# Attention woven with weight expansion: the contexts' second half in two buffers, the queries' parts in one, one weight chunk in every woven step

## The chip, the cores and the metric

One core of a Trainium2 chip runs the whole program. The metric is the device time of one execution, in microseconds (us). The kernel before takes 1877.12 us (median of 3 runs, 1872.4 to 1878.45).

## What is computed

A decoder layer on x of 8 sequences, 256 tokens and 512 channels, in float32:

```python
q, k, v = x @ wq.T, x @ wk.T, x @ wv.T            # 32 query heads, 8 key/value heads of 128
s = (q . k) / sqrt(128), masked to j <= i and i - j < 64
x1 = layernorm(x + softmax(s) @ v @ wo.T)
Wg, Wu, Wd = NF4_CODE[codes] * absmax per 64      # 1792 x 512, 1792 x 512, 512 x 1792
out = layernorm(x1 + (silu(x1 @ Wg.T) * (x1 @ Wu.T)) @ Wd.T)
```

## The kernel before, in words

Every float32 product is made of three passes over two parts of each factor: HI (a copy to fp32r, made by ScalarE, ACT) and LO (the rest, made by VectorE, DVE, or by GpSimd, POOL). Five engines run programs of their own, written in this file in their final order, and meet at semaphores; the queue of SyncE (SP) issues all DMAs. Nothing is planned by a tool: an engine does what stands next in its program, or waits.

The stages are: values v of all tokens (L638, to 98 us); 32 products of q and k ahead of the attention; the woven stage; seven steps of attention alone; the feed-forward of 28 steps, 7 slices of hidden units by 4 blocks of tokens (L800, L819; 1390 to 1857 us); the last norms.

**Products.** q and k are made two heads at a time in a Strassen-Winograd scheme: 40 rounds of 7 products (`slot` 0 to 6, six matmuls each, L663) in three PSUM banks. ACT keeps some of the sums (`s_sb`, and C21 in `c_sb`), DVE adds others into `c_sb` (`combine`, L1112), SP stores them to `qk_scr`. Quadrants C11 and C22 share one of the three buffers of `c_sb` (`BUFFER`, L67), so DVE adds C22 only when C11 has been stored (L1109). `after(p)` on each engine is what follows product p: the split of a weight part for the next round (`split_w`), sums of weights (`sums_w`, `last_sum_w` on POOL).

**Steps.** A step n is a group of four query heads and one sequence (64 steps, STEPS). Steps 0 to 56 also hold 4 or 5 products each, 35 in 8 steps; they stand at five places (0 to 4) of a step, the same on every engine (`PLACED`, L91 to L94). PE's step n is: scores(n, 1) of the second pair of heads, place 0, `project_out(n-2, 0)`, place 1, `context(n-1)`, place 2, scores(n+1, 0), place 3, `project_out(n-2, 1)`, place 4, `turn_probs(n)` (eight transposes). Both halves of the projection go to one bank `Y`, so each waits for DVE's addition of the half before it (`y_added`, L720, `add_y` L1193).

ACT's step n is: `split_probs(n-1)`, `exps(n, 0)`, place 0, `exps(n, 1)`, place 1, `split_context(n-1)` for both halves (bp 0 and 1), place 2, four `pair_values`, place 3, four more, `pack`, `split_wo`, `split_qk(n+2)`, place 4. DVE's is: `split_probs(n-1)`, `softmax_max(n, 1)`, place 0, `add_y(n-2, 0)`, place 1, `split_context(n-1)`, place 2, `softmax_max(n+1, 0)`, place 3, `merge`, `add_y(n-2, 1)`, place 4, `take_bits`. POOL's is: `split_qk(n+1)`, place 0, `normalize(n, 0)`, place 1, `normalize(n, 1)`, places 2 and 3, `split_wo`, place 4, `scale`.

**Contexts.** `o_parts` holds the HI and LO parts of one context, of both halves of tokens. ACT may write half bp of context n-1 only when the projection of that half of context n-2 has been read (L955). For half 1 this is `project_out(n-2, 1)`, which stands on PE after scores(n+1, 0) and place 3 of the same step.

**Chunks.** The 84 chunks of the feed-forward's weights are expanded from their codes: ACT makes eight lines of values (`pair_values`, L915) and the bytes (`pack`), DVE the bits (`take_bits`, L1135) and three predicated copies (`merge`, L1149), POOL scales and splits (`scale`, three operations), SP loads codes and absmax and stores the parts (`park`). Chunks 0 to 34 (MID) are made in woven steps of which two in three hold one (`MID_STEPS`, L114: not where n % 3 is 1, nor 23 to 25, where the factors are switched to the second half of the tokens); the other 49 in the feed-forward.

**Queries.** `q_parts` has two buffers, as `k_parts` has. `qk_raw`, what is loaded for a step, has one: `load_qk(n+2)` waits until all parts of n+1 are made (L463).

## Time and profile before

| | us |
|---|---|
| median of 3 runs | 1877.12 |
| the profiled execution | 1876.96 |
| its span, first to last instruction | 1874.9 |
| PE busy in the span | 1648.5 (88%) |
| DVE busy | 1189.6 (63%) |
| ACT busy | 994.7 (53%) |
| POOL busy | 1002.6 (53%) |

The profile is of one execution. PE is TensorE's matmuls; a name as `L724` is a line of the kernel above, `ps` a PSUM bank. "Idle before" an instruction is the time in which its engine did nothing ahead of it, with what ended that; "issue" stands where the profile shows no releaser. Where a stretch is given by its steps, a step begins with ACT's first `pt_parts` copy of it.

### The profile page before, as it was taken

Reading aid. Unit: us, or ns where it says so; the run is one execution under the profiler, and the core shown is the slowest. Engines: PE = TensorE matmul, PEld = TensorE weight load, DVE = VectorE, ACT = ScalarE, POOL = GpSimd, SP = SyncE. Lnnn points to the kernel's source line nnn. Section 1 sums busy time; section 2 is a strip of 40 time slices with the busy share of each in tenths; the row PEclk is TensorE's granted clock in tenths of the full one; section 3 lists DMA queues with packets and bytes.
Section 4 is the critical chain, followed back from the end, with each engine's and each line's share of the span. In section 5 each row is a group of like instructions: output and inputs, shape, how many; then the busy total and the mean of one; then the engine's idle time right before and its main releaser. Section 6 shows DMA issues by size and latency. Waiting matters only on the chain.

```text
span 1874.9 us, 25777 instructions
## 1 busy us (share of the span) xinstructions
PE 1648.5 (88%) x7792; PEld 1354.1 (72%) x7792; DVE 1189.6 (63%) x2731; ACT 994.7 (53%) x2952; POOL 1002.6 (53%) x1038
## 2 busy tenths in 40 slices
PE   8988888888888988888788888878999999999997
PEld 6866666766766767666676667767878777887885
DVE  5425666666757756666656665765786766776635
ACT  4446565555546656556555555654644545544412
POOL 2347555655656656565655566664605544555513
PEclk9999999989999999999999999998999999999999
DMA  9965444434343644365343435343613234333302
GB/s 306 308 218 171 133 141 133 142 114 135 118 158 102 197 146 130 121 199 164 116 147 116 139 112 166 110 128 108 212 42 117 84 126 142 102 117 124 110 17 90
DMA packets 174169, 260.51 MB, mean 139 GB/s; under 512 B 15568, under 2 KB 132432, under 8 KB 174032
## 3 DMA queue, kind: packets, MB, share of 16 engines
q1 hardware_dynamic: 174032, 258.86, 42.5%
q8 instruction: 64, 1.05, 0.2%
q14 instruction: 73, 0.60, 0.1%
HBM read 169.67 MB, written 89.13 MB: 138 GB/s over the span
## 4 chain that ended last, share of the span: by engine, by line
PE 62%; DVE 11%; issue 8%; ACT 7%; DMA 6%; POOL 4%; SPq 1%; ACTq 0%; DVEq 0%; POOLq 0%
PE ps L724 18%; PE ps L663 17%; PE ps L800 9%; PE ps L819 5%; PE ps L711 4%; PE ps L678 4%; PE ps L638 4%; DMA code_sb_late<-codes 3%; DVE probs L1164 2%; ACT pair_value_late L915 2%; DVE pair_value_mid L1149 2%; DVE probs L1159 2%; ACT o_parts L830 1%; PE ps L680 1%; DVE c_sb L1077 1%
## 5 line engine op out<-in xcount | busy, mean ns | idle before, releaser
L663 PE MATMUL ps<-xc,wc 128*128 128x512 f32 x1680 | 456.4, 411 | 100.5 <-DVE c_sb L1077 55.9
L724 PE MATMUL ps<-wo_parts,o_parts 128*128 128x512 f32 x1536 | 400.7, 413 | 58.6 <-issue 58.5
L663 PEld LDWEIGHTS ps<-xc,wc 128*128 128x128 f32 x1680 | 314.6, 196 | 176.5 <-issue 82.7
L724 PEld LDWEIGHTS ps<-wo_parts,o_parts 128*128 128x128 f32 x1536 | 305.2, 201 | 135.3 <-issue 68.9
L800 PE MATMUL ps<-x_parts,ffn_w 128*128 128x512 f32 x1344 | 309.6, 389 | 0.0
L1074 DVE TENSOR_TENSOR o_parts<-ps,o_parts 128x512 fp32r<-128x512 f32 x128 | 88.2, 691 | 331.2 <-ACT o_parts L830 331.2
L800 PEld LDWEIGHTS ps<-x_parts,ffn_w 128*128 128x128 f32 x1344 | 252.2, 188 | 52.2
L942 ACT ACTIVATE probs<-probs,neg_max 128x128 f32<-128x128 f32 x512 | 199.2, 396 | 138.2 <-DVE neg_max L1169 138.0
L1373 POOL TENSOR_TENSOR hid<-hid_f,hid 128x512 fp32r<-128x512 f32 x56 | 101.6, 1836 | 252.9 <-ACT hid L830 252.9
L830 ACT ACTIVATE o_parts<-ps 128x512 fp32r<-128x512 f32 x128 | 75.5, 591 | 294.8 <-PE ps L724 284.3
L1373 POOL TENSOR_TENSOR wc<-w_raw,wc 128x256 fp32r<-128x256 f32 x120 | 88.3, 736 | 180.3 <-ACT wc L830 180.0
L1077 DVE TENSOR_TENSOR acc<-ps,acc 128x512 f32<-128x512 f32 x240 | 158.1, 680 | 31.5 <-PE ps L724 23.1
L915 ACT ACTIVATE pair_value_late<-code_bits_late 128x256 f32<-128x256 uint8 x392 | 125.5, 404 | 86.1 <-POOL w_split_late L1373 76.0
L1149 DVE COPY_PREDICATED pair_value_late<-code_bits_late,pair_value_late 128x1024 f32<-128x1024 uint8 x147 | 164.8, 1121 | 8.1 <-ACT pair_value_late L915 4.8
L819 PE MATMUL ps<-ffn_w,hid 128*128 128x512 f32 x672 | 159.3, 393 | 7.1 <-DVE acc L1077 7.1
L1373 POOL TENSOR_TENSOR q_parts<-qk_raw,q_parts 128x512 fp32r<-128x512 f32 x128 | 163.9, 1304 | 0.0
L678 PE MATMUL ps<-k_parts,q_parts 128*128 128x256 f32 x512 | 133.2, 337 | 31.1 <-DVE row_max L1164 31.1
L1373 POOL TENSOR_TENSOR wo_parts<-wo_raw,wo_parts 128x512 fp32r<-128x512 f32 x64 | 97.7, 1527 | 114.4 <-ACT wo_parts L830 114.4
L1373 POOL TENSOR_TENSOR probs<-probs,row_inv 128x512 f32<-128x512 f32 x128 | 137.0, 1071 | 36.1 <-DVE row_inv L1175 36.1
L819 PEld LDWEIGHTS ps<-ffn_w,hid 128*128 128x128 f32 x672 | 126.6, 189 | 36.8 <-issue 7.4
L1149 DVE COPY_PREDICATED pair_value_mid<-code_bits_mid,pair_value_mid 128x1024 f32<-128x1024 uint8 (+2 forms) x105 | 131.8, 1255 | 7.0 <-ACT pair_value_mid L915 3.8
L678 PEld LDWEIGHTS ps<-k_parts,q_parts 128*128 128x128 f32 x512 | 99.0, 193 | 41.0 <-issue 39.7
(81 smaller groups left out, 2696.5 us busy)
## 6 DMA issues: line engine op xcount, KB each, us to landing
qk_scr<-c_sb SPq DMA_DIRECT2D x160, 256.0 KB, 3.7
qk_raw<-qk_scr SPq DMA_DIRECT2D x64, 640.0 KB, 4.3
v_parts<-v_scr SPq DMA_DIRECT2D x192, 128.0 KB, 3.6
ffn_w<-ffn_parts SPq DMA_DIRECT2D x21, 1024.0 KB, 8.5
w_raw<-w_units SPq DMA_DIRECT2D x40, 512.0 KB, 4.9
v_scr<-v_stage SPq DMA_DIRECT2D x32, 512.0 KB, 4.6
wo_raw<-w_o SPq DMA_DIRECT2D x64, 256.0 KB, 4.7
ffn_parts<-w_split_late SPq DMA_DIRECT2D x49, 256.0 KB, 2.8
```

Of the source, the lines that this page charges most:

```text
L663: mm = nc.tensor.matmul(to, wc[:, slot, s, k, :], xc[:, slot, m, k, :], start=(slot in (0, 1, 3) and k == 0 and n == 0), stop=(k == 1 and ...
L678: nc.tensor.matmul(score[:, j, :, :], q_parts[n % 2][:, HI, c, j, :], k_parts[n % 2][:, :, ws:ws + P], start=True, stop=False)
L724: mm = nc.tensor.matmul(Y, o_parts[:, s, h, tt * P:(tt + 1) * P], wo_parts[:, (HQ * gq + h) % WO_RING, m, :], start=(h == 0 and k == 0), s ...
L800: mm = nc.tensor.matmul(GU[2 * c + kind], w[:, st_, i, col:col + P], xp[tb // 2][:, mv, k, (tb % 2) * 512:(tb % 2) * 512 + 512], start=(k ...
L819: mm = nc.tensor.matmul(DOWN[tt], hid[(s - 1) % 2][:, st_, c, tt * P:(tt + 1) * P], w[:, mv, 4 + c, :], start=(c == 0 and n == 0), stop=(c ...
L830: return nc.scalar.activation(dst, src, ACT.Copy)
L915: pair = nc.scalar.activation(ck.buffer("pair")[:, k, :], ck.buffer("bits")[:, 0, :], ACT.Copy, bias=base, scale=slope)
L942: e = nc.scalar.activation(at_, at_, ACT.Exp, bias=neg_max[:, c, j:j + 1], scale=SCALE, accum_out=row_sum[:, c, j:j + 1])
L1074: return nc.vector.tensor_tensor(dst, src, f32(hi), ALU.subtract)
L1077: return nc.vector.tensor_tensor(dst, a, b, ALU.add)
L1149: nc.vector.copy_predicated(view[:, :, 0, :], ck.buffer("bits")[:, level:level + 1, :].broadcast_to([P, 8 >> level, CW]), view[:, :, 1 << ...
L1373: return nc.gpsimd.tensor_tensor(dst, a, b, op)
```

## The change

- `o_parts` gets three places of one half each: half 0 always in place 0, half 1 of context n in place 1 or 2 by n % 2 (`o_half`). ACT waits, for half 1 of context n, for the projection of context n-2 instead of n-1.
- `q_parts` gets one buffer instead of two. ACT's and POOL's `split_qk` becomes `split_kq` (keys and the first pair of heads) at its old place on ACT and ahead of place 4 on POOL, one step earlier than there before, and `split_q(n+1, 1)` (the second pair) at the head of step n, each behind the scores that read what it overwrites.
- `c_sb` gets four buffers instead of three, one for each quadrant.
- `MID_STEPS` loses `n % 3 != 1`: 52 chunks lie in woven steps, one in each of steps 2 to 56 but 23 to 25, and 32 in the feed-forward (49 before).
- SP issues `load_wo` ahead of `load_qk`, and `mid_chunk` (park and absmax) at place 2 instead of 1.
- POOL splits each weight part one place later, `last_sum_w` follows slot 3, and `scale` of a chunk stands in the next step, behind place 0.

```diff
-MID_STEPS = [n_ for n_ in range(2, STEPS) if busy(n_) and n_ % 3 != 1 and not min(SWITCH_STEPS) <= n_ <= max(SWITCH_STEPS) + 1]
+MID_STEPS = [n_ for n_ in range(2, STEPS) if busy(n_) and not min(SWITCH_STEPS) <= n_ <= max(SWITCH_STEPS) + 1]
...
-                o_parts = sb("o_parts", [P, 2, HQ, N], F32R, st)
+                o_parts = sb("o_parts", [P, 3, 2, HQ, P], F32R, st)
...
+        def o_half(n, bp):
+            return o_parts[:, bp * (1 + n % 2), :, :, :]
...
# SP
                         if n in MID_STEPS[:-1]:
                             load_codes(MID_CHUNK[n] + 1)
+                        if n in WO_STEPS:
+                            load_wo(n + 2)
                         if n + 2 < STEPS:
                             load_qk(n + 2)
-                        if n in WO_STEPS:
-                            load_wo(n + 2)
+                    if place == 2:
                         if n in MID_STEPS:
                             mid_chunk(MID_CHUNK[n])
...
# ACT
+            def split_q(n, c):
+                if n > 0:
+                    act.wait_ge(scores_done, 2 * (n - 1) + c + 1)
+                copy(q_parts[:, HI, c, :, :].rearrange("p j (h q) -> p j h q", h=2),
+                     qk_raw[:, 2 * c:2 * c + 2, :].rearrange("p h (j q) -> p j h q", j=NB)).then_inc(qk_hi, 1)
...
                     act.wait_ge(ctx_done, 2 * n + bp + 1)
-                    if n > 0:
-                        act.wait_ge(y_done, 2 * (n - 1) + bp + 1)
+                    if n > bp:
+                        act.wait_ge(y_done, 2 * (n - 1 - bp) + bp + 1)
...
# DVE, combine
                 dve.wait_ge(s_copied, 3 * r + copies)
-                if quad == C22:
-                    dve.wait_ge(c_stored[C11], 16 * r + 16)
-                elif r > 0:
-                    dve.wait_ge(c_stored[C22 if quad == C11 else quad], 16 * r)
+                if r > 0:
+                    dve.wait_ge(c_stored[quad], 16 * r)
...
# POOL
             def after(p):
+                r, slot = divmod(p - 1, SLOTS)
+                if p > 0 and r + 1 < R and slot not in BY_DVE:
+                    split_w(r + 1, slot)
...
                 if n + 1 < STEPS:
-                    split_qk(n + 1)
+                    split_q(n + 1, 1)
                 placed(0)
+                if n - 1 in MID_STEPS:
+                    scale(MID_CHUNK[n - 1])
                 normalize(n, 0)
...
                     split_wo(*WO_STEPS[n])
+                if n + 2 < STEPS:
+                    split_kq(n + 2)
                 placed(4)
-                if n in MID_STEPS:
-                    scale(MID_CHUNK[n])
```

PE's and DVE's programs keep the order that they have, but for the `merge` and `take_bits` of 17 chunks that move from the feed-forward to woven steps on DVE. ACT in step 10, from `exps(10, 1)` on, before (a copy to `o_parts` is a half of a context, `wc` a weight part, `s_sb` a kept sum):

```order
L942 ACTIVATE probs,row_sum<-probs,neg_max 128x128 x4
L830 ACTIVATE wc<-w_raw 128x256
L830 ACTIVATE o_parts<-ps 128x2x4x64 x2
L830 ACTIVATE s_sb<-ps 128x512
L830 ACTIVATE wc<-w_raw 128x256 x2
L830 ACTIVATE wo_parts<-wo_raw 128x512
L830 ACTIVATE k_parts<-qk_raw 128x256
L830 ACTIVATE q_parts<-qk_raw 128x512 x2
```

And the same step in the changed kernel:

```order
L948 ACTIVATE probs,row_sum<-probs,neg_max 128x128 x4
L832 ACTIVATE wc<-w_raw 128x256
L832 ACTIVATE o_parts<-ps 128x2x4x64 x2
L832 ACTIVATE s_sb<-ps 128x512
L832 ACTIVATE wc<-w_raw 128x256
L917 ACTIVATE pair_value_mid<-code_bits_mid 128x256 x4
L832 ACTIVATE wc<-w_raw 128x256
L917 ACTIVATE pair_value_mid<-code_bits_mid 128x256 x4
L832 ACTIVATE code_u_mid<-code_sb_mid 128x256
L832 ACTIVATE wo_parts<-wo_raw 128x512
L832 ACTIVATE k_parts<-qk_raw 128x256
L832 ACTIVATE q_parts<-qk_raw 128x512
```

Step 10 now holds a chunk, as steps 9 and 11 did already, and one copy of the queries has left its end; it stands at the head of step 11.

POOL from the head of step 11 to its second normalizing, before (`probs<-probs,row_inv` is `normalize`):

```order
L1373 TENSOR_TENSOR k_parts<-qk_raw,k_parts 128x256
L1373 TENSOR_TENSOR q_parts<-qk_raw,q_parts 128x512 x2
L1373 TENSOR_TENSOR wc<-w_tmp,wc 128x256
L1373 TENSOR_TENSOR probs<-probs,row_inv 128x512
L1373 TENSOR_TENSOR wc<-w_raw,wc 128x256
L1373 TENSOR_TENSOR probs<-probs,row_inv 128x512
```

And in the changed kernel, from the end of step 10 on (`w_raw<-w_raw,w_tmp` is `last_sum_w`):

```order
L1381 TENSOR_TENSOR k_parts<-qk_raw,k_parts 128x256
L1381 TENSOR_TENSOR q_parts<-qk_raw,q_parts 128x512 x2
L1381 TENSOR_TENSOR w_raw<-w_raw,w_tmp 128x256
L1381 TENSOR_TENSOR pair_value_mid<-pair_value_mid,absmax_sb_mid 128x256
L1381 TENSOR_TENSOR w_split_mid<-pair_value_mid,absmax_sb_mid 128x256
L1381 TENSOR_TENSOR w_split_mid<-pair_value_mid,w_split_mid 128x256
L1381 TENSOR_TENSOR probs<-probs,row_inv 128x512
L1381 TENSOR_TENSOR wc<-w_tmp,wc 128x256
L1381 TENSOR_TENSOR probs<-probs,row_inv 128x512
```

Before, all three rows of keys and queries belong to step 11. Now the keys and the first pair of queries (of two in `x2`) are made at the end of step 10 and only the second at the head of step 11, and the three operations of `scale` for step 10's chunk stand ahead of the first `normalize`.

## Rows read from the trace of the kernel before

**Rows 1.** The page: span of the profiled execution
```profile
span 1874.9 us, 25777 instructions
```

**Rows 2.** Windows, steps 2 to 57: start:end, us, busy PE, PEld, DVE, ACT, POOL; clock, DMA, GB/s
```profile
181.00:1311.00 1130.00, 952.43 (x4642) 782.49 (x4643) 737.34 (x1936) 647.25 (x2037) 665.60 (x709) 0.94 0.43 136
```

**Rows 3.** Waits in steps 2 to 57: total us, times, longest
```profile
DVE o_parts L1074 <- ACT o_parts L830: 320.2, 103, 6.9
ACT o_parts L830 <- PE ps L724: 280.1, 55, 7.0
...
PE ps L724 <- issue: 54.9, 24, 3.2
PE ps L663 <- DVE c_sb L1077: 49.5, 18, 4.3
...
PE ps L663 <- ACT s_sb L830: 32.7, 18, 2.5
```

**Rows 4.** Timeline of PE in steps 36 and 37: start, us, [idle before, releaser]
```profile
870.12 1.21 PE L698 MATMUL ps<-ident,probs 128*128 128x128 f32 x8
...
873.49 2.89 PE L724 MATMUL ps<-wo_parts,o_parts 128*128 128x512 f32 x12
...
879.84 1.60 PE L663 MATMUL ps<-xc,wc 128*128 128x512 f32 x6
881.29 2.89 PE L724 MATMUL ps<-wo_parts,o_parts 128*128 128x512 f32 x12
...
885.74 1.06 PE L698 MATMUL ps<-ident,probs 128*128 128x128 f32 x8 [0.21 <-DVE o_parts L1074]
...
893.02 4.31 PE L724 MATMUL ps<-wo_parts,o_parts 128*128 128x512 f32 x12 [3.17 <-issue]
```

**Rows 5.** Timeline of ACT, same stretch
```profile
884.27 0.60 ACT L830 ACTIVATE o_parts<-ps 128x512 fp32r<-128x512 f32 x1 [5.21 <-PE ps L724]
884.76 1.32 ACT L915 ACTIVATE pair_value_mid<-code_bits_mid 128x256 f32<-128x256 uint8 x4
...
886.77 1.32 ACT L915 ACTIVATE pair_value_mid<-code_bits_mid 128x256 f32<-128x256 uint8 x4
...
898.13 0.40 ACT L942 ACTIVATE probs<-probs,neg_max 128x128 f32<-128x128 f32 x1 [4.26 <-DVE neg_max L1169]
...
900.48 0.58 ACT L830 ACTIVATE o_parts<-ps 128x512 fp32r<-128x512 f32 x1
```

**Rows 6.** Timeline of DVE, same stretch
```profile
888.13 4.22 DVE L1149 COPY_PREDICATED pair_value_mid<-code_bits_mid,pair_value_mid 128x1024 f32<-128x1024 uint8 x3 [0.44 <-ACT pair_value_mid L915]
892.25 0.68 DVE L1077 TENSOR_TENSOR acc<-ps,acc 128x512 f32<-128x512 f32 x1
...
898.01 0.17 DVE L1175 RECIPROCAL row_inv<-row_sum 128x4 f32<-128x4 f32 x1
```

**Rows 7.** Windows: first and last of the 21 steps with a chunk and four products
```profile
203.13:224.25 21.12, 15.47 (x65) 12.62 (x66) 14.76 (x37) 12.37 (x40) 12.44 (x14) 0.86 0.34 106
...
1235.17:1254.64 19.47, 14.15 (x75) 11.82 (x75) 14.89 (x37) 12.53 (x42) 11.72 (x13) 1.00 0.34 109
```

**Rows 8.** Groups: shapes xcount | busy us, mean ns of one | idle before, releaser
```profile
L1149 DVE COPY_PREDICATED pair_value_late<-code_bits_late,pair_value_late 128x1024 f32<-128x1024 uint8 x147 | 164.8, 1121 | 8.1 <-ACT pair_value_late L915 4.8
...
L1149 DVE COPY_PREDICATED pair_value_mid<-code_bits_mid,pair_value_mid 128x1024 f32<-128x1024 uint8 (+2 forms) x105 | 131.8, 1255 | 7.0 <-ACT pair_value_mid L915 3.8
...
L915 ACT ACTIVATE pair_value_mid<-code_bits_mid 128x256 f32<-128x256 uint8 x280 | 92.5, 406 | 0.0
...
L1135 DVE TENSOR_TENSOR code_bits_mid<-code_u_mid,bit_of 128x256 int32<-128x256 int32 x35 | 24.6, 703 | 0.0
```

**Rows 9.** One line, L1169: duration ns min/median/max
```profile
L1169 DVE TENSOR_SCALAR neg_max<-row_max x128: 170/530/1332, 159.5 to 1366.3; 128x4 f32<-128x4 f32 x128
```

**Rows 10.** Groups on the page: the down projection of the feed-forward
```profile
L819 PE MATMUL ps<-ffn_w,hid 128*128 128x512 f32 x672 | 159.3, 393 | 7.1 <-DVE acc L1077 7.1
```

**Rows 11.** Timeline of PE ahead of step 0
```profile
149.61 7.31 PE L663 MATMUL ps<-xc,wc 128*128 128x512 f32 x24 [4.00 <-DVE c_sb L1077]
```

More of the change, by code:

```diff
@@ L190, in decoder_layer @@
                 s_sb = sb("s_sb", [P, 2, 512], F32, st)
-                c_sb = sb("c_sb", [P, 3, 512], F32, st)
+                c_sb = sb("c_sb", [P, 4, 512], F32, st)
                 qk_raw = sb("qk_raw", [P, 5, N], F32, st)
                 k_parts = [sb(f"k_parts{n}", [P, 2, N], F32R, st) for n in range(2)]
-                q_parts = [sb(f"q_parts{n}", [P, 2, 2, NB, P], F32R, st) for n in range(2)]
+                q_parts = sb("q_parts", [P, 2, 2, NB, P], F32R, st)
                 v_parts = [sb(f"v_parts{n}", [P, 3, 2, P], F32R, st) for n in range(2)]
@@ L424, in store_quad @@
                 sp.dma_start(qk_scr[b0:b0 + 2, :, UNITS[u][c], :].rearrange("b p n -> p b n"),
-                             c_sb[:, BUFFER[quad], :].rearrange("p (b n) -> p b n", b=2)).then_inc(c_stored[quad], 16)
+                             c_sb[:, quad, :].rearrange("p (b n) -> p b n", b=2)).then_inc(c_stored[quad], 16)
             def load_xs(slot):
@@ L585, in _ @@
                             park(MID - 1)
-                    if place == 2:
                         if n + 1 < STEPS:
@@ L723, in project_out @@
                     for k, (s, m) in enumerate(PASSES):
-                        mm = nc.tensor.matmul(Y, o_parts[:, s, h, tt * P:(tt + 1) * P],
+                        mm = nc.tensor.matmul(Y, o_half(n, tt)[:, s, h, :],
                                               wo_parts[:, (HQ * gq + h) % WO_RING, m, :], start=(h == 0 and k == 0),
@@ L888, in after @@
                         act.wait_ge(c_stored[C21], 16 * r)
-                    copy(c_sb[:, BUFFER[C21], :], W_BANK["a"]).then_inc(c21_done, 1)
+                    copy(c_sb[:, C21, :], W_BANK["a"]).then_inc(c21_done, 1)
                 if r + 1 < R:
@@ L925, in split_qk @@
                     act.wait_ge(scores_done, 2 * (n - 2) + 2)
-                copy(k_parts[i][:, HI, :], qk_raw[:, 4, :]).then_inc(qk_hi, 1)
-                for c in range(2):
-                    copy(q_parts[i][:, HI, c, :, :].rearrange("p j (h q) -> p j h q", h=2),
-                         qk_raw[:, 2 * c:2 * c + 2, :].rearrange("p h (j q) -> p j h q", j=NB)).then_inc(qk_hi, 1)
+                copy(k_parts[n % 2][:, HI, :], qk_raw[:, 4, :]).then_inc(qk_hi, 1)
+                split_q(n, 0)
             def split_wo(gq, h):
@@ L953, in split_context @@
                     act.wait_ge(ctx_done, 2 * n + bp + 1)
-                    if n > 0:
-                        act.wait_ge(y_done, 2 * (n - 1) + bp + 1)
-                    copy(o_parts[:, HI, :, bp * P:(bp + 1) * P].rearrange("p h (k q) -> p k h q", k=2),
+                    if n > bp:
+                        act.wait_ge(y_done, 2 * (n - 1 - bp) + bp + 1)
+                    copy(o_half(n, bp)[:, HI, :, :].rearrange("p h (k q) -> p k h q", k=2),
                          CTX[bp].rearrange("p (k h q) -> p k h q", k=2, h=HQ)).then_inc(o_hi, 1)
@@ L994, in _ @@
                 if p == SLOTS * rounds_of(0) + 6:
-                    split_qk(0)
-            split_qk(1)
+                    split_kq(0)
+                    split_q(0, 1)
+            split_kq(1)
             for n in range(STEPS + 2):
@@ L1004, in _ @@
                     split_probs(n - 1)
+                if n + 1 < STEPS:
+                    split_q(n + 1, 1)
                 if n < STEPS:
@@ L1107, in combine @@
                 dve.wait_ge(s_copied, 3 * r + copies)
-                if quad == C22:
-                    dve.wait_ge(c_stored[C11], 16 * r + 16)
-                elif r > 0:
-                    dve.wait_ge(c_stored[C22 if quad == C11 else quad], 16 * r)
-                add(c_sb[:, BUFFER[quad], :], W_BANK["c" if quad == C11 else "b"], s_sb[:, kept, :]).then_inc(c_added, 1)
+                if r > 0:
+                    dve.wait_ge(c_stored[quad], 16 * r)
+                add(c_sb[:, quad, :], W_BANK["c" if quad == C11 else "b"], s_sb[:, kept, :]).then_inc(c_added, 1)
             def after(p):
@@ L1184, in split_context @@
                     dve.wait_ge(o_hi, 2 * n + bp + 1)
-                    view = [o_parts[:, s, :, bp * P:(bp + 1) * P].rearrange("p h (k q) -> p k h q", k=2) for s in (HI, LO)]
+                    view = [o_half(n, bp)[:, s, :, :].rearrange("p h (k q) -> p k h q", k=2) for s in (HI, LO)]
                     low(view[LO], CTX[bp].rearrange("p (k h q) -> p k h q", k=2, h=HQ), view[HI]).then_inc(o_lo, 1)
@@ L1418, in after @@
                         sums_w(r + 1)
-                    if slot == 2:
+                    if slot == 3:
                         last_sum_w(r + 1)
-                    if slot not in BY_DVE:
-                        split_w(r + 1, slot)
             def scale(f):
@@ L1475, in _ @@
                 if p == SLOTS * rounds_of(0) + 6:
-                    split_qk(0)
+                    split_kq(0)
+                    split_q(0, 1)
+            split_kq(1)
             for n in range(STEPS):
```

27 lines of the change are left out of this document (13 added, 14 removed).

## The prediction

> **What bounds the kernel now.** I read the stages first. Steps 2 to 57 take 1130 us of a span of 1874.9 us [rows 1, 2], which is 20.2 us a step; every edit but one acts there. In that stretch no engine is full: PE is busy for 952 us, DVE 737, POOL 666, ACT 647, and PE's granted clock is 0.94 [rows 2], so idle time and the slower matmuls after it make up what could be won.
>
> The waits tell where it goes [rows 3]. The two longest are one wait: ACT's copy of a context waits 280 us for PE's projection (L724), and DVE's part of it waits 320 us for that copy. PE's own idle time is smaller: 55 us before L724 without a named releaser, 50 us for `c_sb` of DVE, 33 us for `s_sb` of ACT.
>
> The timelines of one step show how they hang together. Step 36 runs from the transposes at 870.12 to those at 885.74 [rows 4], and nearly nothing stops PE in it: 885.74 less the idle 0.21 less 870.12 is 15.4 us. That is PE's floor for a step of four products. Six matmuls of a product take 1.45 us (879.84 to 881.29), and a step has 35/8 = 4.375 products, so PE's floor is 15.4 + 0.375 x 1.45 = 15.95 us a step. The same step on ACT: the second half of the context is copied at 884.27 after 5.21 us of idle time, released by PE's L724 [rows 5], the projection that began at 881.29 [rows 4]. The context had been ready before scores and product, some 5 us earlier. Behind this copy stand the eight lines of a chunk's values (884.76 and 886.77), and DVE's merge, which needs them, starts at 888.13 and ends at 892.25, with `add_y` behind it [rows 6]. PE wants to project at 889.9, finds `Y` not yet added, stands for 3.17 us and then needs 4.31 us for what took 2.89 [rows 4]. So the "issue" wait of L724 is a wait for `y_added`, and its cause lies in the copy that waited for PE.
>
> A check of this reading on the kernel as it is. From the merge's start to PE's projection: 893.02 - 888.13 = 4.89. From there to the copy of the second half, by the undisturbed step, 884.27 - 873.49 = 10.78 [rows 4, 5]. From this copy to the next merge 888.13 - 884.27 = 3.86 [rows 5, 6]. Sum 19.5 us for a step that holds a chunk and four products. The 21 such steps have a mean of 19.8 us, the first 21.1 and the last 19.5 [rows 7]. The loop goes through PE, and the wait on the projection is what closes it.
>
> **The second half in two places.** The copy of context n-1's half 1 then waits for the projection of the step before, which is long done. The loop that is left runs through DVE and ACT alone: merge, `add_y`, a product's part, bits, `pt_parts` and the maxima, from 888.13 to 898.01 = 9.88 us [rows 6]; the exps, place 1 and up to the first half's copy, 898.13 to 900.48 with 0.12 ahead = 2.47 us [rows 5]; that copy 0.60; then the second copy, values, place 3, values, 3.86 as above. Sum 16.8 us. It lies 0.85 us over PE's floor, so PE waits for `Y` by about that, and no more for `s_sb`. The fifth product of three steps in eight adds some 0.8 us on ACT and DVE, 0.3 in the mean. For slips I add 0.4, a little more than the check above needed (19.8 - 19.5). **17.5 us a step.**
>
> **One chunk in every step.** This is in the 17.5: the loop was summed with a merge in it. A chunk costs DVE three copies of 1255 ns and bits of 703 ns, 4.5 us, and ACT eight values of 406 ns [rows 8]. DVE's load per step becomes 737/56 + 17 x 4.5/56 = 14.5 us, under 17.5. Without the first edit these 17 chunks would have lengthened 17 steps. 56 x 17.5 = 980, 1130 - 980 = **-150 us**.
>
> In the feed-forward PE does not stop but for 7.1 us ahead of L819, released by DVE's `acc` [rows 10]; all the rest of PE's time there is its matmuls. With 32 chunks instead of 49 DVE is on time: **-7 us**, and no more, since the work taken off was hidden.
>
> **Queries in one buffer, by halves.** ACT's new copy at the head of a step waits for scores(n, 1), which PE runs right behind the transposes that ACT waits for there anyway; it delays `exps(n, 0)` by about 1 us. After `exps(n, 0)` ACT waits for DVE's maxima (4.26 us at 898.13 [rows 5]), which covers it; if that cover went, it would cost 1 us a step at most. POOL's part for the next scores is made a step's half earlier than needed. Taken at nothing, bounds 0 and +1 us a step.
>
> **Own buffer for C22.** PE stood 4.00 us at 149.61 for a sum that waited for a store of C11 [rows 11]; DVE does not wait for it now: **-4 us**. In the woven steps the wait is already inside the loop.
>
> **Loads, `scale`, POOL's places.** SP's new order takes `load_wo` from behind the wait for the queries. `scale` one step later stands ahead of `normalize`, whose row sums come only after DVE's maxima; POOL's load is 666/56 us and 0.7 us more, 12.6 of 17.5. Both cost nothing; if POOL falls behind, `turn_probs` waits for `normalize`. At step 23 the first load of the new x factors waits for the scale of step 22's chunk: up to 2 us, once.
>
> **The sum.** -150 - 7 - 4 = -161 us against the profiled execution's 1876.96 us (the median of the runs is 1877.12): **1716 us**.
>
> **A row that speaks against it.** The same copies of L1149 take 1255 ns in the woven stage and 1121 ns in the feed-forward [rows 8], and `neg_max`, four numbers wide, takes between 170 and 1332 ns [rows 9]; the one at 897 us is nearly 1 us long. DVE is held up by something that is denser in the woven stage. The Trainium skill (SBUF — State Buffer, Who interferes with whom) says that a DVE instruction with two SBUF inputs, or in a 2-port mode, and a GpSimd instruction that reads SBUF exclude each other for a whole instruction. By that rule a POOL that works for 12.6 of 17.5 us, not for 11.9 of 20.2, would hold DVE longer in every step, and the sum would come out as in the second rival.
>
> **Rivals.**
> 1. *PE becomes the bound.* The DVE and ACT loop of 16.8 us was read where bits and `neg_max` were long; with short ones it is about 16 us, and PE's floor holds: 56 x 15.95 = 893, so -237 - 11: 1629 us. Nearer to it lies a loop of 16.8 with no slips: -189 - 11 = 1677. For: `neg_max` has a median of 530 ns. Against: three engines within 10% of each other don't all run without waits.
> 2. *DVE is held up.* If merge takes its 4.22 us of [rows 6] rather than 3 x 1.255 = 3.77, and bits, `neg_max` (twice) and the weight parts are as long as their longest, a step has 1.5 us more, 19.0 us: 56 x 19.0 = 1064, -66 - 11: 1800 us; half of it gives 1758 us. For: rows 8 and 9. Against: the loop was already read from a step with such values.
> 3. *Slower.* The merge isn't early enough, and `add_y` behind it makes PE stand in each of the 17 steps that get a chunk: 3.17 + (4.31 - 2.89) = 4.6 us each [rows 4], +78 - 7 = +71, 1948 us. PE comes to the projection 10.0 us after scores(n+1, 0) (879.84 to 889.85), and merge and `add_y` take 4.9, so it decides from the point where the merge starts more than 5.1 us after those scores. For: ACT has two copies, eight values and place 3 to do before. Against: place 3 ends at 881.29, and the second four values, behind `s_sb` and `wc` of that place, take 2 us and more (they end at 888.1), so the merge could start at about 883.5, 3.7 us after the scores.
> 4. *The change doesn't do it.* ACT's copy, freed of one wait, is held at the head of the step by the scores and the maxima of DVE, by 1.5 us more than reckoned, and only the feed-forward and C22 gain fully: 19 us a step again or no gain at all, 1800 to 1877 us.
>
> **Numbers.** Forecast (1690 to 1745) 0.55; PE's bound or a loop without slips (below 1690) 0.15; DVE held up (1745 to 1860) 0.20; no difference 0.03; slower 0.07. The range leaves out the outermost of both sides: from 1670, just under the loop without slips, to 1790, most of rival 2. A difference of over 0.3% is about what a measurement of this kernel can tell. Faster 0.90, within 0.3% 0.03, slower 0.07.
>
> **What will show it.** ACT's `o_parts` should no longer wait for L724, and DVE's for ACT by a third of what it was; steps 2 to 57 should take some 980 us, with PE's clock near 1; the idle time before L724 should be short pieces; L819 should have none; L1149's mean tells rival 2. I am wrong in the main step if the `o_parts` wait is gone and the steps are still 19 us and more: then another wait had been hidden under it.

## The result, and the profile after

The changed kernel takes **1670.4 us** (median of 4 runs, 1665.81 to 1671.32), the kernel before 1876.2 in the same session (4 runs). The ratio is 0.89, 95% interval 0.8877 to 0.8923: 206 us less, where 161 were forecast. The forecast was 1716 us. The time lies 46 us below it, under the part of the range that was held likeliest (1690 to 1745), and 0.4 us above the lowest value that the range took in at all (1670). The profiled execution took 1671.18 us.

The page's first line, for [rows 1]:

```profile
span 1669.2 us, 25792 instructions
```

The windows of four stages, columns as in [rows 2]: up to step 2, steps 2 to 57, steps 58 to 63, the rest:

```profile
0.00:175.45 175.45, 157.89 (x698) 128.15 (x698) 82.82 (x171) 86.53 (x193) 80.87 (x91) 0.98 0.80 268
175.45:1117.60 942.15, 892.01 (x4634) 751.88 (x4635) 803.04 (x2000) 697.35 (x2190) 739.71 (x759) 0.99 0.56 172
1117.60:1174.70 57.10, 55.98 (x324) 48.56 (x323) 45.17 (x161) 41.43 (x141) 33.92 (x32) 1.00 0.60 191
1174.70:1669.20 494.50, 478.88 (x2141) 396.78 (x2139) 264.52 (x400) 172.37 (x432) 167.69 (x158) 0.99 0.24 81
```

With a step beginning at ACT's first `pt_parts` copy, before's stages were 181.7, 1129.7, 59.5 and 504.1 us. So the differences are -6.2, -187.6, -2.4 and -9.6. The woven steps hold nine tenths of the gain: 16.8 us a step instead of 20.2 (forecast 17.5), with 66 us more DVE work in them, and PE's clock at 0.99 instead of 0.94.

The waits of steps 2 to 57, for [rows 3] (total us, times, longest; `c_sb` is the sum of DVE that frees the bank of a product):

```profile
ACT probs L948 <- DVE neg_max L1177: 152.0, 53, 4.3
DVE o_parts L1084 <- ACT o_parts L832: 49.3, 54, 2.0
PE ps L665 <- DVE c_sb L1087: 34.2, 24, 2.7
DVE pair_value_mid L1157 <- ACT pair_value_mid L917: 28.0, 34, 1.4
...
PE ps L726 <- issue: 12.8, 15, 2.0
```

ACT's 280 us for the projection are gone, DVE's 320 us for ACT's copy are 49, and PE's wait ahead of the projection has fallen from 54.9 to 12.8 us. PE's wait for `c_sb` is the one that shrank least, 49.5 to 34.2, and it is now PE's largest.

The loop that the forecast summed can be read in step 20. DVE, from one merge to the next:

```profile
476.64 3.96 DVE L1157 COPY_PREDICATED pair_value_mid<-code_bits_mid,pair_value_mid 128x1024 f32<-128x1024 uint8 x3
...
481.68 0.41 DVE L1143 TENSOR_TENSOR code_bits_mid<-code_u_mid,bit_of 128x256 int32<-128x256 int32 x1
...
484.89 0.69 DVE L1177 TENSOR_SCALAR neg_max<-row_max 128x4 f32<-128x4 f32 x1
485.49 0.16 DVE L1183 RECIPROCAL row_inv<-row_sum 128x4 f32<-128x4 f32 x1
...
492.94 3.96 DVE L1157 COPY_PREDICATED pair_value_mid<-code_bits_mid,pair_value_mid 128x1024 f32<-128x1024 uint8 x3 [1.12 <-ACT pair_value_mid L917]
```

ACT in the same stretch:

```profile
485.62 0.40 ACT L948 ACTIVATE probs<-probs,neg_max 128x128 f32<-128x128 f32 x1 [2.52 <-DVE neg_max L1177]
...
487.48 1.06 ACT L832 ACTIVATE o_parts<-ps 128x512 fp32r<-128x512 f32 x2
489.57 1.34 ACT L917 ACTIVATE pair_value_mid<-code_bits_mid 128x256 f32<-128x256 uint8 x4 [1.03 <-POOL w_split_mid L1381]
```

Both halves of the context are copied in one piece now (1.06 us, no wait), where [rows 5] had a single half behind 5.21 us. The loop by the forecast's own pieces: merge to `row_inv` 8.85 us (forecast 9.88), exps up to the copy 487.48 - 485.49 = 1.99 (2.47), copies and values to the next merge 492.94 - 487.48 = 5.46 (0.60 + 3.86 = 4.46). The sum is 16.3, not 16.8, and 1.03 of it is a wait for POOL's scale, which all of steps 2 to 57 show for 4.1 us in total. Without that wait the loop of this step is 15.3 us, no longer than PE's 15.4 for four products. Step 20 is on the short side, as its bits took 0.41 us and their mean in these steps is 1.03. With the means of the three DVE operations that vary (three merge copies of 1.301 us, bits 1.027, `neg_max` 0.315) my estimate for the loop is 15.5 us: as long as PE's floor, and not 0.85 to 1.4 us longer, as forecast.

The steps themselves agree. The 31 steps with four products (without 24 and 25) have a mean of 15.85 us (15.4 to 16.5), and PE has next to no idle time in them (in step 6 it is busy for 16.15 of 16.15 us). Of the steps with five products, 19 (without 23 and 26) have 18.55 us (16.1 to 21.2), though the fifth product is only 1.45 us of PE [rows 4]. The surplus lies in single stops. One of 2.7 us stands in steps 7, 15, 23, 31, 39, 47 and 55 alike; step 34 has one as long at another place, in this kernel and in e1, e5, e9 to e11 and e13 to e15 too (2.7 to 4.4 us), and its cause was not looked for. PE in step 7:

```profile
256.74 0.22 PE L682 MATMUL ps<-k_parts,q_parts 128*128 128x128 f32 x1
259.68 2.90 PE L665 MATMUL ps<-xc,wc 128*128 128x512 f32 x6 [2.72 <-DVE c_sb L1087]
```

And DVE there:

```profile
254.45 3.91 DVE L1157 COPY_PREDICATED pair_value_mid<-code_bits_mid,pair_value_mid 128x1024 f32<-128x1024 uint8 x3 [0.66 <-ACT pair_value_mid L917]
258.26 0.68 DVE L1087 TENSOR_TENSOR acc<-ps,acc 128x512 f32<-128x512 f32 x1
258.86 0.68 DVE L1087 TENSOR_TENSOR c_sb<-ps,s_sb 128x512 f32<-128x512 f32 x1
```

Slot 5 of a round stands at place 4 of step 6. Its sum (C22, which frees the bank that slot 6 writes) stands on DVE behind step 6's merge, and slot 6 stands at place 0 of step 7. The forecast had followed `Y` behind the merge, and not this bank. The kernel before had the same stop, and in those of the seven steps alone that follow a step with a chunk: 3.4 us in steps 7, 31, 39 and 55, 1.8 in step 15, and 0.2 in steps 23 and 47, as steps 22 and 46 held none. (e3 below, where they hold one, has 3.4 and 1.9 us there.) PE in before's step 7:

```profile
284.27 2.90 PE L663 MATMUL ps<-xc,wc 128*128 128x512 f32 x6 [3.40 <-DVE c_sb L1077]
```

These stops are 16 of the 49.5 us of [rows 3], so the forecast could have read them there. Most of the rest, 4.3 us in each of steps 3, 11, 19 and on, is gone in the change.

In step 7 of the change the stop costs twice, as the windows of PE's idle stretch, of the product behind it and of the projection after that show (the last three columns are granted clock, DMA share and GB/s):

```profile
256.96:259.68 2.72, 0.00 (x1) 0.03 (x1) 2.69 (x5) 2.72 (x11) 2.72 (x3) 0.97 0.01 3
259.68:262.38 2.70, 2.70 (x7) 2.15 (x7) 2.67 (x5) 0.20 (x2) 2.70 (x4) 0.50 0.71 211
262.38:265.42 3.04, 3.04 (x13) 2.47 (x12) 1.93 (x11) 2.07 (x9) 2.96 (x4) 0.91 0.90 232
```

After 2.72 us without a matmul the granted clock is 0.50, the lower of its two levels (1.2 GHz), and six matmuls take 2.90 us for the 1.60 that they take in the undisturbed step of [rows 4]. That second cost is not paid each time. The same window behind the stop of 2.73 us in step 55:

```profile
1073.63:1076.33 2.70, 2.70 (x12) 2.22 (x13) 2.67 (x5) 0.60 (x3) 2.70 (x4) 1.00 0.70 212
```

In step 31 the clock is 0.50 too; in 39, 23 and 15 it is 0.61, 0.71 and 0.74; in steps 47 and 55 it stays at 1.00 after a stop of the same length.

### The profile page after: what moved, and what is told of

Read it like the earlier page. It is cut to its first block, busy times and chain, and to the rows that moved or that the text cites. A ratio compares the mean times of both kernels' runs of the same rounds, so it can differ in the third digit from the quotient of the medians.

```text
span 1669.2 us, 25792 instructions
## 1 busy us (share of the span) xinstructions
PE 1584.8 (95%) x7792; PEld 1325.4 (79%) x7792; DVE 1195.5 (72%) x2731; ACT 997.7 (60%) x2952; POOL 1022.2 (61%) x1038
## 3 DMA queue, kind: packets, MB, share of 16 engines
q1 hardware_dynamic: 174032, 258.86, 48.9%
## 4 chain that ended last, share of the span: by engine, by line
PE 50%; DVE 22%; ACT 11%; POOL 7%; issue 7%; DMA 3%; SPq 0%; DVEq 0%; ACTq 0%; POOLq 0%
PE ps L802 18%; PE ps L665 9%; PE ps L821 9%; DVE pair_value_mid L1157 7%; PE ps L726 6%; ACT pair_value_mid L917 4%; PE ps L640 4%; DVE pt_parts L1084 3%; DVE probs L1172 2%; DVE code_bits_mid L1143 2%; PE ps L713 2%; POOL q_parts L1381 2%; DVE probs L1167 2%; PE ps L680 2%; ACT probs L948 1%
## 5 line engine op out<-in xcount | busy, mean ns | idle before, releaser
L665 PE MATMUL ps<-xc,wc 128*128 128x512 f32 x1680 | 443.1, 402 | 46.8 <-DVE c_sb L1087 34.2
L726 PE MATMUL ps<-wo_parts,o_parts 128*128 128x512 f32 x1536 | 380.8, 397 | 16.8 <-issue 16.8
L726 PEld LDWEIGHTS ps<-wo_parts,o_parts 128*128 128x128 f32 x1536 | 291.1, 192 | 87.1 <-issue 24.8
L1381 POOL TENSOR_TENSOR hid<-hid_f,hid 128x512 fp32r<-128x512 f32 x56 | 85.1, 1542 | 318.1 <-ACT hid L832 318.1
L1157 DVE COPY_PREDICATED pair_value_mid<-code_bits_mid,pair_value_mid 128x1024 f32<-128x1024 uint8 x156 | 203.0, 1301 | 32.0 <-ACT pair_value_mid L917 28.0
L1052 ACT ACTIVATE silu_g<-ps 128x512 f32<-128x512 f32 x56 | 33.5, 598 | 267.3 <-PE ps L802 267.3
L1381 POOL TENSOR_TENSOR q_parts<-qk_raw,q_parts 128x512 fp32r<-128x512 f32 x128 | 182.0, 1428 | 2.9 <-ACT q_parts L832 2.8
L821 PE MATMUL ps<-ffn_w,hid 128*128 128x512 f32 x672 | 156.7, 389 | 0.0
L821 PEld LDWEIGHTS ps<-ffn_w,hid 128*128 128x128 f32 x672 | 126.2, 188 | 26.2
L917 ACT ACTIVATE pair_value_mid<-code_bits_mid 128x256 f32<-128x256 uint8 x416 | 138.0, 407 | 10.1 <-issue 5.1
L1324 DVE TENSOR_TENSOR hid_f<-ps,silu_g 128x512 f32<-128x512 f32 x56 | 38.4, 686 | 119.2 <-ACT silu_g L1052 119.2
L1084 DVE TENSOR_TENSOR o_parts<-ps,o_parts 128x512 fp32r<-128x512 f32 x128 | 83.8, 686 | 54.9 <-ACT o_parts L832 54.6
L1172 DVE CUSTOM_DVE_ANT_0 probs<-ps,probs 128x128 f32<-128x128 f32 x512 | 118.3, 287 | 4.4
L682 PE MATMUL ps<-k_parts,q_parts 128*128 128x128 f32 x512 | 114.3, 223 | 0.0
```

What stands on the lines that cost most here:

```text
L665: mm = nc.tensor.matmul(to, wc[:, slot, s, k, :], xc[:, slot, m, k, :], start=(slot in (0, 1, 3) and k == 0 and n == 0), stop=(k == 1 and ...
L726: mm = nc.tensor.matmul(Y, o_half(n, tt)[:, s, h, :], wo_parts[:, (HQ * gq + h) % WO_RING, m, :], start=(h == 0 and k == 0), stop=(h == HQ ...
L821: mm = nc.tensor.matmul(DOWN[tt], hid[(s - 1) % 2][:, st_, c, tt * P:(tt + 1) * P], w[:, mv, 4 + c, :], start=(c == 0 and n == 0), stop=(c ...
L917: pair = nc.scalar.activation(ck.buffer("pair")[:, k, :], ck.buffer("bits")[:, 0, :], ACT.Copy, bias=base, scale=slope)
L1084: return nc.vector.tensor_tensor(dst, src, f32(hi), ALU.subtract)
L1157: nc.vector.copy_predicated(view[:, :, 0, :], ck.buffer("bits")[:, level:level + 1, :].broadcast_to([P, 8 >> level, CW]), view[:, :, 1 << ...
```

## The experiments

All were timed in 3 rounds against the kernel before. "Woven" is steps 2 to 57, "rest" what stands behind step 63, both of the profiled execution. Chunks are those in woven steps.

| kernel | us | ratio, 95% interval | woven | rest |
|---|---|---|---|---|
| before, 35 chunks | 1876.2 | 1 | 1129.7 | 504.1 |
| the change, 52 chunks | 1670.4 | 0.8877 to 0.8923 | 942.1 | 494.5 |
| e1 second place and queries alone, 35 | 1655.68 | 0.8809 to 0.8835 | 912.1 | 502.2 |
| e2 queries alone, 35 | 1890.84 | 1.0049 to 1.0100 | 1146.1 | 505.3 |
| e3 chunks alone, 52 | 1930.64 | 1.0274 to 1.0308 | 1188.5 | 494.8 |
| e4 change, one place, 52 | 1928.28 | 1.0248 to 1.0290 | 1199.0 | 494.6 |
| e5 change, 35 | 1641.18 | 0.8731 to 0.8760 | 904.3 | 503.5 |
| e6 change, C11 and C22 share, 52 | 1673.67 | 0.8908 to 0.8935 | 940.3 | 494.6 |
| e7 change, SP's old order, 52 | 1672.56 | 0.8899 to 0.8943 | 943.1 | 492.9 |
| e8 change, POOL's old order, 52 | 1672.14 | 0.8899 to 0.8929 | 952.9 | 492.9 |
| e9 merge cut in two, 52 | 1648.87 | 0.8776 to 0.8810 | 925.6 | 493.1 |
| e10 merge cut in two, 35 | **1625.80** | 0.8656 to 0.8695 | 889.7 | 501.7 |
| e11 not where n % 8 is 6, 45 | 1639.38 | 0.8728 to 0.8766 | 912.3 | 494.6 |
| e12 even steps only, 27 | 1690.15 | 0.8998 to 0.9033 | 900.3 | 551.4 |
| e13 not where n % 8 is 3, 45 | 1662.68 | 0.8844 to 0.8896 | 934.9 | 494.4 |
| e14 cut, not where n % 8 is 2, 45 | 1646.75 | 0.8757 to 0.8813 | 920.4 | 492.8 |
| e15 cut, not where n % 8 is 6, 45 | 1643.29 | 0.8745 to 0.8779 | 915.3 | 493.1 |

### Which part brings the gain: e1 to e4

e1 is the kernel before with the second place for half 1, for which the queries in one buffer make room in SBUF (two places beside both buffers of the queries don't fit, so that pair was not tried):

```diff
-                o_parts = sb("o_parts", [P, 2, HQ, N], F32R, st)
+                o_parts = sb("o_parts", [P, 3, 2, HQ, P], F32R, st)
...
-                    if n > 0:
-                        act.wait_ge(y_done, 2 * (n - 1) + bp + 1)
+                    if n > bp:
+                        act.wait_ge(y_done, 2 * (n - 1 - bp) + bp + 1)
```

> The kernel before with two edits alone: the contexts' second half in two places, and the queries' parts in one buffer by halves (which frees the room for it). 35 chunks in the woven steps, three buffers of c_sb, SP's and POOL's old order. Theory (the copy that waited for the projection closed the loop, and opening it gives nearly all): steps 2 to 57 fall from 1130 us to about 945, total 1690 us (1675 to 1705), 20 above the whole change for C22's buffer, the feed-forward's waits and the SP order. Rival (the new order of POOL and SP, which takes waits off POOL, is needed for it): steps still 18 us and more, total 1750 or above.

e1 is 15 us faster than the whole change. The waits of its woven steps (total us, times, longest):

```profile
DVE o_parts L1086 <- ACT o_parts L834: 51.4, 54, 2.0
...
PE ps L667 <- DVE c_sb L1089: 19.4, 17, 3.3
...
PE ps L728 <- issue: 6.6, 6, 1.8
```

Opening the loop, with the queries' buffer that it needs, takes 1129.7 - 912.1 = 218 us off the woven steps, and leaves PE with less idle time than the whole change has (29 us against 50). The expectation of 1690 us was 34 too high, and I had thought that the rest of the change would bring 20 us more; it costs 15.

e2, the queries of e1 without the second place:

> The kernel before with the queries' parts in one buffer alone. Theory (the copy at the head of ACT's step is covered by its wait for the maxima): 1877 us, at most 8 more. Rival 4 of the prediction (ACT is held at the head of each step by scores and maxima): 1 to 1.5 us a step, 1930 to 1960 us.

Slower by 0.75%, 16 us in the woven steps or 0.3 us a step. The cost lies in the bounds of the prediction (0 to 1 us a step), and not at the value that it took; it is twice what was expected for this run (at most 8 us).

e3, the kernel before with `n_ % 3 != 1` taken out of `MID_STEPS`:

> The kernel before with a chunk in every woven step alone (52 in woven steps, 32 in the feed-forward). Theory: the loop through PE holds in all steps, 17 steps get 1.5 us longer and the feed-forward 9 us shorter: 1893 us (1880 to 1910). Rival 3's price (each added chunk makes PE stand before the projection and run slowly after it): 4.6 us each, 1945 us. If chunks were free there: 1868 us.

In the closed loop 17 chunks cost 59 us in the woven steps, 3.5 us each, and give 9 back later. Of PE's waits in e3's woven steps:

```profile
PE ps L724 <- issue: 85.8, 36, 3.6
PE ps L663 <- DVE c_sb L1077: 52.6, 21, 4.3
```

Against [rows 3] the wait for `Y` grew from 54.9 to 85.8 us, as rival 3 had it: its mechanism is there, at 3.5 us a chunk instead of 4.6, as long as the loop is closed. The time is 38 us above what I expected of this run, since 1.5 us a chunk was too little.

e4, the change with `o_parts` as before (the reverse of e1's diff):

> The changed kernel with the contexts' second half back in one place, and its wait for the projection of the same step; all else of the change stays. Theory: the loop of 19.5 us with four products comes back in every step, total 1885 us (1860 to 1910), so the gain of 206 us is gone. Rival (the gain is in the other edits): 1700 us or less.

All else together is 2.7% slower than before, and 43 us above my expectation: the steps with four products take 20.8 us, not 19.5. So the second place decides: it is worth 1928.28 - 1670.4 = 258 us with 52 chunks, and about 235 with 35 (e2 less e1).

### What the chunks cost in the open loop: e5, e11, e13

e5, the change with `n_ % 3 != 1` back in `MID_STEPS`:

> The changed kernel with 35 chunks in the woven steps and 49 in the feed-forward, as before; all else of the change stays. Theory (each chunk put into a step that had none costs more there, 1.8 us, than it saves in the feed-forward, 0.55 us): steps 2 to 57 fall from 942 to about 912 us as in the run with two edits alone, the feed-forward takes 9 us more, total 1649 us (1642 to 1657). Rival (it is the new order of POOL and SP that makes the whole change 15 us slower than two edits of it): 1670 to 1680 us.

Without the 17 chunks the kernel is 29 us faster, 8 us under my number: 38 us less in the woven steps, 9 more behind them. Of the 38, 25 are PE's idle time (50 us in the change, 25 in e5) and 13 are matmuls that took longer (892 us busy, 879 in e5). PE's wait for `c_sb` in e5's woven steps, for 34.2 in the change:

```profile
PE ps L665 <- DVE c_sb L1087: 18.4, 14, 2.7
```

The four-product steps have a mean of 15.45 us, so PE's floor was read well. e5 has the edits that e1 lacks (C22's buffer, SP's and POOL's order) with the same 35 chunks, and is 14.5 us faster than e1: 8 us of it in the woven steps, 5 ahead of them, 2 in steps 58 to 63.

Work or place? e11 leaves seven chunks out of the woven steps, those whose merge stands ahead of slot 5's sum, and e13 is its control, seven others:

```diff
-MID_STEPS = [n_ for n_ in range(2, STEPS) if busy(n_) and not ...
+MID_STEPS = [n_ for n_ in range(2, STEPS) if busy(n_) and n_ % 8 != 6 and not ...    # e11
+MID_STEPS = [n_ for n_ in range(2, STEPS) if busy(n_) and n_ % 8 != 3 and not ...    # e13
```

> The changed kernel without a chunk in steps with n % 8 = 6 (where slot 5 lies at place 4 and slot 6 at place 0 of the next), so 46 or so in woven steps and the rest in the feed-forward. Theory: as the turned order, and the other steps have a merge in each: 1648 us (1642 to 1656). Rival (each chunk costs its part wherever it lies, 29 us for 17): 1658 us or more.

> The change with 45 chunks too, but the seven left out of the woven steps are those of the steps n % 8 == 3 (four products, PE at its floor there). Control for the run without the chunks of n % 8 == 6 (1639.4 us, woven steps 912). If the place of the chunk is what costs (the sum of C22 stuck behind the merge of step n % 8 == 6): the waits of 2.7 us in steps 7, 15, ... stay, woven steps about 937 to 942, time 1666 to 1671. If the number of chunks costs (each 2 us or more of DVE and ACT work): woven steps 925 or less, 1655 or less.

e11 gains 31 us on the change, more than I expected of it, e13 7.7: its time lies between its two expectations, nearer to that of the place. DVE's sum in e11, the one that stood at 258.86:

```profile
252.80 0.68 DVE L1087 TENSOR_TENSOR c_sb<-ps,s_sb 128x512 f32<-128x512 f32 x1
```

And PE's slot 6, at the head of step 7:

```profile
255.09 1.60 PE L665 MATMUL ps<-xc,wc 128*128 128x512 f32 x6
```

Step 7 takes 16.08 us for 19.83, which is the stop of 2.72 and some 1.0 of slow matmuls; step 6 takes 15.47 for 16.15. That is 4.4 us in these two steps, and 30 in all woven steps for the seven chunks (942.1 and 912.3), 4.3 each. e13 still has all seven stops of 2.7 us (steps 7, 15, 23 and on), and its seven chunks were worth 7 us (942.1 and 934.9), 1 each. So where a chunk stands sets most of its price.

The number costs too. e11's seven chunks are not seven of the seventeen that the change adds: the change added those of steps 22 and 46, and those of steps 6, 14, 30, 38 and 54 stood there before and stand in e5, with their stops. At e11's price the two make 9 of the 38 us between e5 and the change, which leaves some 29 for the other fifteen, 2 us each (an estimate). Part of it is the same wait at another place: PE stands for 1.8 us ahead of slot 6 in steps 10, 18, 42 and 50 of the change, and for less than 0.2 in e5. In the feed-forward 39 chunks take as long as 32 (494.6 and 494.5 us), and 49 take 9 us more, so of these 29 us the feed-forward gives 9 back.

### Reordering the merge: e9, e10, e14, e15

If the sum stuck behind the merge is the cause, two of the three merge copies can stand behind it:

```diff
                     if n in MID_STEPS:
-                        merge(MID_CHUNK[n])
+                        merge(MID_CHUNK[n], (1,))
                     if 0 <= n - 2:
                         add_y(n - 2, 1)
                     placed(4)
+                    if n in MID_STEPS:
+                        merge(MID_CHUNK[n], (2, 3))
```

> The changed kernel with DVE's order in a step turned: the first of merge's three copies, add_y, place 4, then the other two copies. Theory (a chunk costs in steps 7, 10, 15 and their like, where PE's slot 6 waits for the sum C22, which stands behind the merge): the 2.7 us waits of L665 for c_sb go and those 8 steps get 2 us shorter, the others stay at PE's floor: 1652 us (1645 to 1662). Rival (DVE's whole load of a step is the bound, wherever add_y and the sum stand): within 5 us of 1670 us.

The 2.7 us stops of steps 7, 15, ... are gone, and the time falls by 21.5 us, not by e11's 31: the stops of steps 10, 18, 42 and 50 grow from 1.8 to 2.8 us, and that of step 34 from 2.7 to 4.4. e10 is e9 with 35 chunks:

> The turned order of DVE with 35 chunks in the woven steps. Theory: the five such waits that are left with 35 chunks go: 1632 us (1626 to 1638). Rival (nothing left to win there): 1641 us.

It is the fastest of all, 1625.8 us, 0.8676 of before and 45 us under the change. Against e9, 17 chunks fewer take 36 us off the woven steps (925.6 and 889.7), 2.1 us each, although e9 no longer has the stops of steps 7, 15 and on. Over half of it is PE's wait for `c_sb`, 30.4 us in e9 and in e10:

```profile
PE ps L665 <- DVE c_sb L1087: 11.1, 12, 2.9
```

e10's woven steps, and its feed-forward stage:

```profile
174.66:1064.33 889.67, 874.72 (x4633) 745.21 (x4634) 720.01 (x1932) 654.62 (x2037) 683.72 (x708) 1.00 0.57 172
1121.21:1622.89 501.68, 479.45 (x2141) 395.00 (x2139) 327.90 (x468) 220.44 (x585) 222.97 (x209) 0.99 0.29 98
```

PE is busy for 98% of the woven steps. That is the time of rival 1 of the prediction, in another kernel than the one that it was written for: 889.7 us, where it had 893.

e15 and e14 leave seven chunks out of e9:

> The same order with the merge cut in two, without the chunks of n % 8 == 6. The cut had already taken the waits of steps 7, 15, ... away, so by the theory of the place leaving these chunks out adds little: 1642 to 1649 us. If these chunks cost by their work, it adds up with the 25 us that they gave without the cut: 1625 us or less.

> The order of DVE with the merge cut in two (1648.9 us), without the chunks of the steps n % 8 == 2: the waits for c_sb of 2.8 us left in steps 10, 18, 42, 50 and of 4.4 us in 34 should go or shrink, 5 x 3 = 15 us, feed-forward unchanged at 493 to 495: 1634 us by the place of the chunk. If a wait only goes to another sum of the same round, 1645 us and more.

e15 gains 5.6 us on e9, where e11 gained 31 on the change: the cut had taken the same wait. e14 gains 2 us of the 15 expected: the stops of 2.8 us in steps 10, 18, 42 and 50 stay although these steps hold no chunk. DVE in its step 10:

```profile
307.14 0.68 DVE L1167 TENSOR_TENSOR probs<-ps,mask_sb 128x512 f32<-128x512 f32 x1
308.82 0.43 DVE L1177 TENSOR_SCALAR neg_max<-row_max 128x4 f32<-128x4 f32 x1
309.17 0.17 DVE L1183 RECIPROCAL row_inv<-row_sum 128x4 f32<-128x4 f32 x1
309.26 0.66 DVE L1087 TENSOR_TENSOR c_sb<-ps,s_sb 128x512 f32<-128x512 f32 x1
```

PE waits 2.82 us for this sum at 310.06. It stands behind the maxima of step 10, which stand behind step 9's merge; step 10's own chunk comes only after it, so I had left out a chunk that couldn't matter. Whether step 9's would do it was not tried; in e10 the stops of steps 18 and 42 are gone although steps 17 and 41 hold a chunk, so one merge ahead of the sum does not make the stop by itself.

### The small parts: e6, e7, e8

e6 is the change with C11 and C22 in one buffer again:

> The changed kernel with three buffers of c_sb, C11 and C22 in one, as before. Theory: PE stands ahead of step 0 for the stores of C11 again, 6 us, and hardly in the woven steps: 1676 us (1673 to 1684). Rival (DVE's wait for the store lies in the loop now): 1690 us or more.

The medians can't tell the two apart. The prologue can: step 2 starts at 178.6 us in e6, at 175.5 in the change, and in the mean of the twelve kernels with a buffer of its own for C22 at 174.7 (171.8 to 176.3), in that of the five with a shared one at 179.8 (178.6 to 181.7).

e7 is the change with `load_wo` behind `load_qk` and `mid_chunk` at place 1; e8 has `split_w` and `last_sum_w` at their old places and `scale` at the end of the step:

> The changed kernel with SP's old order (the queries' load ahead of wo's, park and absmax at place 1). Theory: the queries, wo and absmax still land in time in the woven steps; the steps of attention alone get 0.3 us longer each: 1672 us (1669 to 1677). Rival (SP, which now has a park to wait for in every step, holds the stores or the queries): 1685 us or more.

> The changed kernel with POOL's old order: each weight part at its own place, last_sum_w behind slot 2, scale at the end of its own step. Theory: scale then waits for the merge with POOL's next work behind it, and ACT no longer waits for scale; POOL has room: 1672 us (1662 to 1685). Rival 1 (POOL's waits in order come back, the second half of the queries is late and PE stands before the scores): 1700 us or more. Rival 2 (scale at its old place is better, since ACT's values no longer wait for it): 1662 us or less.

Neither differs from the change in time. e7's steps 58 to 63 take 61.0 us for the change's 57.1, so the loads' order accounts for the 2.4 us won there. e8's woven steps read 952.9 us, but in an execution of 1680.6 us, 8 us over its median. There PE's wait for POOL's `wc` comes up (10.4 us in total, 4 times), and `neg_max` takes 500 ns in the mean, 315 in the change; what a longer `neg_max` costs can't be read from it.

### The other end: e12

e12 puts chunks into even steps only, so that 57 remain for the feed-forward:

> The changed kernel with a chunk in even steps alone, 26 or so, so that the feed-forward has 58. Theory: the woven steps are at PE's floor already with 35, and win 5 us at most; the feed-forward's waits of L821 for DVE grow from 7 to 15 us or more, since DVE has 2.6 chunks a step in its first steps: 1642 us (1636 to 1655). Rival (each chunk costs 1.7 us in a woven step and 0.55 in the feed-forward at any count): 1630 us or less.

My number was 48 us too low. The woven steps take 900 us, but the rest takes 551. Waits from 1160 us on, and the group of PE's down projection:

```profile
DVE code_bits_late L1143 <- ACT code_u_late L832: 124.5, 31, 9.0
...
ACT pair_value_late L917 <- POOL w_split_late L1381: 94.3, 20, 6.1
...
L821 PE MATMUL ps<-ffn_w,hid 128*128 128x512 f32 x672 | 170.7, 413 | 42.1 <-DVE acc L1087 42.1
```

PE stands ahead of L821 for up to 9.2 us until DVE's `acc` of the step before has freed the banks, and that `acc` stands on DVE behind the step's merges, which wait for ACT and POOL in turn. Against 32 chunks the feed-forward is 9 us longer with 49 (e5), and 57 us longer with 57.

## Why the prediction was right or wrong, by its own steps

- **What bounds the kernel.** Right, and stronger than I held: the wait of ACT's copy on the projection closed the loop, and opening it gives 218 us in the woven steps with 35 chunks (e1), 258 us in all as the last part added (e4).
- **The loop of 16.8 us and the step of 17.5.** This is the step that failed: the loop through DVE and ACT was to stay 0.85 us over PE's floor, with PE waiting for `Y` by that much in each step, and 0.4 us of slips on top. PE's wait for `Y` is 12.8 us in all 56 steps, where 48 were forecast. The pieces of the loop were read from one step with long `neg_max` and bits and a merge of 4.22 us; in step 20 of the changed kernel merge to maxima took 8.85 for 9.88, and the loop 15.3 us without its wait for POOL, some 15.5 by the means. So it is no longer than PE's floor, and the steps without a stop came to within half a microsecond of that floor. Against 17.2 for four products and 18.0 for five in the forecast, 31 steps took 15.85 (-42 us), 19 took 18.55 (+10), and the other six (23 to 26, 56 and 57; step 23, where the factors are switched, took 23.6) 98.2 for 105 (-7): together the 38 us between 980 and 942.
- **One chunk in every step, "in the 17.5".** Wrong in kind, and hidden in the sum by the first error. In the open loop the 17 chunks cost 38 us in the woven steps and give 9 back (e5), since I compared their work with DVE's slack and checked only `Y` behind the merge. PE waited for another product of DVE behind it, the C22 sum. A chunk right ahead of that sum costs 4.3 us (e11), of which the change added two; the other fifteen cost some 2 us each, by the difference. With the merge cut in two, 17 chunks still cost 36 us (e9, e10). That the measured time comes as near to the forecast as it does is luck: with the 17 chunks at no cost the woven steps would have taken 904 us (e5) and not 980, and what the chunks cost took back half of that error.
- **The feed-forward, -7.** Right in cause: L821 has no idle time left on PE (7.1 us in [rows 10]). The size was -9.6, and -9 by e5 too.
- **C22's own buffer, -4.** Right: 6.2 us came off ahead of step 2 in the change, 3.2 of them back in e6, about 5 in the means.
- **Queries at nothing.** Within its bounds, but 16 us in e2. In the open loop it can't be taken apart from the second place.
- **Loads, scale and POOL's places at nothing.** One by one and with 52 chunks no time can be told from it (e6 to e8), but for the 2.4 us of steps 58 to 63, which were counted as 0. With 35 chunks these edits and C22's buffer together are worth 14.5 us (e1 against e5), where the forecast had 4. Some 8 of them lie in the woven steps, for which it had nothing; which edit brings them was not tried. "Up to 2 us" at the switch can't be separated.
- **The rivals.** Rival 1, PE as the bound, describes four-product steps, and e10 reaches its sum. Its second form (a loop without slips, 1677) lies nearest to the measured time, by two errors that offset each other. The two forms together had a chance of 0.15. Rival 3 holds only while the loop is closed (e3, e4). Rival 4 is out.
- **DVE held up (rival 2).** The rows show it half. Over steps 2 to 57 a merge copy went from 1255 to 1301 ns and bits from 703 to 1027, but `neg_max`, which DVE does twice a step, from 551 to 315. 3 x 0.046 + 0.32 - 2 x 0.24 us is about nothing. The longer ones, on the page and in the groups of the woven steps:

```profile
L1157 DVE COPY_PREDICATED pair_value_mid<-code_bits_mid,pair_value_mid 128x1024 f32<-128x1024 uint8 x156 | 203.0, 1301 | 32.0 <-ACT pair_value_mid L917 28.0
L1143 DVE TENSOR_TENSOR code_bits_mid<-code_u_mid,bit_of 128x256 int32<-128x256 int32 x51 | 52.4, 1027 | 0.0
L1381 POOL TENSOR_TENSOR q_parts<-qk_raw,q_parts 128x512 fp32r<-128x512 f32 x112 | 161.5, 1448 | 0.1
L1381 POOL TENSOR_TENSOR k_parts<-qk_raw,k_parts 128x256 fp32r<-128x256 f32 x55 | 65.0, 1181 | 0.0
```

POOL's keys, half as wide as its queries, take 1181 ns at their new place near DVE's merge and bits, where they took 762 ns before; the queries went from 1304 to 1448. The Trainium skill (SBUF — State Buffer, Who interferes with whom) has a DVE instruction with two SBUF inputs and a GpSimd one that reads SBUF contend for one shared pair of ports, and says that issue order decides who is blocked. The trace fits it, as both engines got longer instructions there, but no run takes the two apart to show it, and it speaks against the price of rival 2: a step took 16.8 us, not 19.0.

## What to carry to other kernels

A loop through three engines is opened at the wait for a buffer that is read late, and a half more of one buffer was worth more than a tenth of the time here; but sum the loop that is left from the shortest forms of its instructions too, and compare both sums with the bound of the busiest engine. When work is put into an engine's slack, list everything that stands behind it until the next meeting point, and who waits for each: here a chunk of 4.5 us of DVE work cost from 1 us (the seven of e13) to 4.3 us (the seven of e11), by its place, although DVE was busy for 80% of the stage. A stop of PE can be paid twice, by its length and by the slow matmuls after it.
